# The last graph's attention: query blocks one by one, and one sum ahead of the last low part

### What does this kernel compute?

```python
x = layernorm(x + relu((adj @ x) @ W0) * mask(x))
q, k, v = x @ Wq.T + bq, x @ Wk.T + bk, x @ Wv.T + bv
weight = adj * exp(q @ k.T)
weight = weight / sum(weight, axis=2)
x = layernorm(x + weight @ v)
```

### What was edited?

The last attention runs all four key blocks of one query before the next query. VectorE makes the reciprocal and the sum of query 0 ahead of the low part of the last key block of the second half. For queries 2 and 3, aggregate, variance and power (GpSimd) are made for each query by itself; the statistics of query 2 go ahead of the shift of queries 0 and 1; each output waits for its own power alone.

```diff
@@ -437,17 +437,15 @@
                         reach(pe, vl_out, m, 2, 2)
 
                     reach(pe, exp_out, m, 4, half * BLOCKS + 2)
-                    for q, keys in ((2 * half, (0, 1)), (2 * half + 1, (0, 1)),
-                                    (2 * half, (2, 3)), (2 * half + 1, (2, 3))):
-                        for k in keys:
+                    for q in (2 * half, 2 * half + 1):
+                        for k in range(BLOCKS):
                             reach(pe, wgth_out, m, 4, half * BLOCKS + k + 1)
                             reach(pe, wgtl_out, m, 4, half * BLOCKS + k + 1)
                             for n, (st, mv) in enumerate(passes(wgt_h, wgt_l, v_h, v_l)):
                                 last = nc.tensor.matmul(psum[:, Q_BANK[q], 0:VCOLS], st[:, k, q * P:(q + 1) * P],
                                                         mv[:, k, :], start=(k == 0 and n == 0),
                                                         stop=(k == BLOCKS - 1 and n == 2))
-                        if k == BLOCKS - 1:
-                            last.then_inc(q_mm, 1)
+                        last.then_inc(q_mm, 1)
 
             def make_x1t(m, half):
                 if is_last(m):
@@ -687,7 +685,7 @@
                     nc.vector.reciprocal(rsum[:, q:q + 1], psum[:, Q_BANK[q], FEATURES:FEATURES + 1]).then_inc(rsum_out, 1)
 
             def add_attention(m, queries):
-                if queries[0] == 0:
+                if 0 in queries:
                     reach(dve, x1b_out, m, 1, 1)
                 for q in queries:
                     reach(dve, rsum_out, m, 4, q + 1)
@@ -709,6 +707,13 @@
                     blocks = slice(2 * pair, 2 * pair + 2)
                     reach(dve, mv2_out, m, 2, pair + 1)
                     nc.vector.tensor_scalar(var2[:, blocks], mv2[:, blocks, 1], EPS, None, ALU.add).then_inc(var2_out, 1)
+
+            def find_variance_of(m, q):
+
+                dve.drain()
+                nc.vector.bn_aggr(mv2[:, q, :], stats2[:, q, :]).then_inc(mv2_out, 1)
+                reach(dve, mv2_out, m, 2, q)
+                nc.vector.tensor_scalar(var2[:, q:q + 1], mv2[:, q:q + 1, 1], EPS, None, ALU.add).then_inc(var2_out, 1)
 
             def find_shift(m, pair):
                 blocks = slice(2 * pair, 2 * pair + 2)
@@ -764,15 +769,15 @@
                     for q in (2, 3):
                         invert_sums(m - 1, (q,))
                         add_attention(m - 1, (q,))
+                        sum_statistics(m - 1, (q,))
                         if q == 2:
                             find_shift(m - 1, 0)
-                        sum_statistics(m - 1, (q,))
-                    find_variances(m - 1, (1,))
-                    reach(dve, rstd2_out, m - 1, 2, 2)
+                        find_variance_of(m - 1, q)
                     reach_dma(dve, stored, m - 3)
-                    for k in (2, 3):
-                        nc.vector.tensor_scalar(yout[:, (m - 1) % 2, k, :], sums(m - 1)[:, k, :], mv2[:, k, 0:1],
-                                                rstd2[:, k:k + 1], ALU.subtract, ALU.mult).then_inc(norm_out_dve, 1)
+                    for q in (2, 3):
+                        reach(dve, rstd2_out, m - 1, 2, q)
+                        nc.vector.tensor_scalar(yout[:, (m - 1) % 2, q, :], sums(m - 1)[:, q, :], mv2[:, q, 0:1],
+                                                rstd2[:, q:q + 1], ALU.subtract, ALU.mult).then_inc(norm_out_dve, 1)
                 if is_first(m + 2):
                     for k in range(BLOCKS):
                         dve.wait_ge(x0_in[k], 16)
@@ -839,6 +844,10 @@
                                                     ALU.mult).then_inc(wgt_out, 1)
                             if k:
                                 split_half(half, k - 1)
+                        if half == 1:
+
+                            invert_sums(m, (0,))
+                            add_attention(m, (0,))
                         split_half(half, BLOCKS - 1)
                 elif now:
                     for k in range(BLOCKS):
@@ -854,10 +863,10 @@
                 if is_last(m + 1):
                     split_x1t(m + 1)
                 if is_last(m):
-                    for q in (0, 1):
-                        invert_sums(m, (q,))
-                        add_attention(m, (q,))
-                        sum_statistics(m, (q,))
+                    sum_statistics(m, (0,))
+                    invert_sums(m, (1,))
+                    add_attention(m, (1,))
+                    sum_statistics(m, (1,))
                 elif now:
 
                     reach(dve, norm_out, m - 1, 2, 2)
@@ -914,6 +923,12 @@
                 nc.gpsimd.tensor_tensor(rstd2[:, blocks], var2[:, blocks], neg_half[:, blocks],
                                         ALU.pow).then_inc(rstd2_out, 1)
 
+            def find_deviation_of(m, q):
+                reach(pool, var2_out, m, 2, q)
+                reach(pool, norm_out, m - 1, 2, 2)
+                nc.gpsimd.tensor_tensor(rstd2[:, q:q + 1], var2[:, q:q + 1], neg_half[:, q:q + 1],
+                                        ALU.pow).then_inc(rstd2_out, 1)
+
             def find_first_deviation(m, half):
                 blocks = slice(2 * half, 2 * half + 2)
                 reach(pool, var1_out, m, 2, half + 1)
@@ -945,9 +960,12 @@
                     find_first_deviation(m + 1, 0)
                     find_first_deviation(m + 1, 1)
                 if exists(m - 1):
-                    if not is_last(m - 1):
+                    if is_last(m - 1):
+                        find_deviation_of(m - 1, 2)
+                        find_deviation_of(m - 1, 3)
+                    else:
                         find_deviation(m - 1, 0)
-                    find_deviation(m - 1, 1)
+                        find_deviation(m - 1, 1)
                 if loads:
                     split_x(m + 2)
                     split_adj(m + 2, (3,))
```

### Where does the old version spend its time?

One profiled execution on the slowest core, in us unless ns is written; L12 is line 12 of the kernel. 1 busy time (PEld: TensorE's weight loads), 2 busy tenths in 40 slices (PEclk: granted clock), 3 DMA queues, 4 the chain that ended last, 5 costly groups with the idle time before them and its releaser, 6 DMA issues.

```text
span 433.7 us, 7566 instructions
## 1 busy us (share of the span) xinstructions
PE 424.5 (98%) x2688; PEld 384.5 (89%) x2688; DVE 349.6 (81%) x931; ACT 280.5 (65%) x569; POOL 193.7 (45%) x159
## 2 busy tenths in 40 slices
PE   7999999999999999999999999999999999999994
PEld 6889899898988989899898988989899898988993
DVE  4878598796969879698796969879698796969796
ACT  4685675767757586675767757586675767743673
POOL 3373454625436363454625436363454625432031
PEclk9999999999999999999999999999999999999998
DMA  7803106023060410506023060411506023010102
GB/s 258 276 37 109 38 2 193 3 66 129 2 195 2 122 73 36 159 0 195 2 72 123 0 196 0 138 59 44 153 0 195 0 72 123 2 50 1 51 0 98
DMA packets 15733, 35.49 MB, mean 82 GB/s; under 512 B 1744, under 2 KB 3024, under 8 KB 15696
## 3 DMA queue, kind: packets, MB, share of 16 engines
q1 hardware_dynamic: 15120, 34.48, 24.9%
q10 hardware_dynamic: 576, 0.52, 0.4%
HBM read 26.61 MB, written 8.39 MB: 81 GB/s over the span
## 4 chain that ended last, share of the span: by engine, by line
PE 92%; DVE 3%; issue 1%; DMA 1%; ACT 1%; POOL 0%; POOLq 0%; DVEq 0%; ACTq 0%
PE psum L428 20%; PE psum L355 19%; PE psum L331 19%; PE psum L317 10%; PE psum L412 10%; PE psum L282 7%; PE psum L286 3%; PE psum L461 3%; DMA adj<-in_adj_t 1%; DVE adj_l L781 1%; DVE wgt L838 0%; DVE wgt_l L830 0%; PE psum L263 0%; DVE x_h L779 0%; DVE y_l L798 0%
## 5 line engine op out<-in xcount | busy, mean ns | idle before, releaser
L905 POOL TENSOR_TENSOR adj_l<-adj,adj_h 128x512 fp32r<-128x512 f32 x56 | 72.2, 1302 | 117.1 <-ACT adj_h L545 117.1
L428 PE MATMUL psum<-v_l,wgt_h 128*128 128x258 f32 x240 | 67.7, 282 | 0.0
L428 PE MATMUL psum<-v_h,wgt_l 128*128 128x258 f32 x240 | 67.7, 282 | 0.0
L428 PE MATMUL psum<-v_h,wgt_h 128*128 128x258 f32 x240 | 67.6, 282 | 0.0
L938 POOL TENSOR_TENSOR x1b<-x,bv 128x1024 f32<-128x1024 f32 x16 | 38.2, 2389 | 52.3 <-DVE u L694 51.1
L681 DVE TENSOR_TENSOR t_l<-psum,t_h 128x512 fp32r<-128x512 f32 x32 | 22.1, 692 | 43.7 <-ACT t_h L549 43.7
L639 ACT ACTIVATE wgt<-psum,c_key 128x512 f32<-128x512 f32 x60 | 41.0, 682 | 21.6 <-PE psum L331 21.4
L617 ACT ACTIVATE wgt_h<-wgt 128x512 fp32r<-128x512 f32 x60 | 37.7, 628 | 16.2 <-DVE wgt L846 16.2
L355 PE MATMUL psum<-adj_h,x_h 128*128 128x512 f32 x120 | 47.7, 401 | 0.3 <-POOL x_l L925 0.3
L331 PE MATMUL psum<-x1t_l,y_h 128*128 128x512 f32 x120 | 46.9, 391 | 0.0
L355 PE MATMUL psum<-adj_l,x_h 128*128 128x512 f32 x120 | 46.4, 391 | 0.3 <-DVE adj_l L781 0.3
(11 more groups left out here) (115 smaller groups left out, 1190.5 us busy)
## 6 DMA issues: line engine op xcount, KB each, us to landing
adj<-in_adj_t SPq DMA_DIRECT2D x64, 256.0 KB, 5.3
xin<-in_x SPq DMA_DIRECT2D x15, 512.0 KB, 6.1
out<-yout SPq DMA_DIRECT2D x15, 512.0 KB, 3.0
xin<-in_x ACTq DMA_DIRECT2D x4, 128.0 KB, 5.8
wq_f<-in_wq_bq SPq DMA_DIRECT2D x1, 258.0 KB, 5.9
w_f<-in_w SPq DMA_DIRECT2D x1, 256.0 KB, 4.8
wk_f<-in_wk SPq DMA_DIRECT2D x1, 256.0 KB, 5.2
wv_f<-in_wv_t SPq DMA_DIRECT2D x1, 256.0 KB, 6.6
```

The source lines that it names most:

```text
L428: last = nc.tensor.matmul(psum[:, Q_BANK[q], 0:VCOLS], st[:, k, q * P:(q + 1) * P], mv[:, k, :], start=(k == 0 and n == 0), stop=(k == BLO ...
L905: nc.gpsimd.tensor_tensor(adj_l[:, k, :], adj[:, m % RING, k, :], as32(adj_h[:, k, :]), ALU.subtract).then_inc(adjl_out, 1)
```

### What were the times without the change?

| | |
|---|---|
| median of 3 runs | 435.65 us (435.56 to 435.97) |
| the profiled execution's own time | 435.7 us |
| its span in the profile | 433.7 us |
| mean granted TensorE clock | 0.997 of full speed |
| PE busy | 424.5 us, 98% |
| VectorE (DVE) busy | 349.6 us, 81% |
| ScalarE (ACT) busy | 280.5 us, 65% |
| GpSimd (POOL) busy | 193.7 us, 45% |
| PE busy from 428.00 to 433.70 us | 0.00 us |
| VectorE busy in the same stretch | 2.20 us |
| the last store, 128 KB, from issue to landing | 1.9 us (median of two) |

### Faster or slower?

About level: a run takes 0.15% less time than it did.

| | before | after |
|---|---|---|
| median | 435.58 us (435.27 to 436.51, 22 runs) | 434.87 us (434.72 to 435.54, 22 runs) |
| ratio of after to before | | 0.9985, 95% interval 0.9979 to 0.9991 |
| the profiled execution's own time and span | 435.7 and 433.7 us | 435.54 and 433.5 us |
| first matmul of the last attention | 421.50 us | 421.97 us |
| from there to the start of query 3's reciprocal | 6.49 us | 6.39 us |

The kernel is faster by 0.15% (0.09 to 0.21%). The spans of the two profiles differ by only 0.2 us, because the profiled execution after is the slowest of its 22: it reaches the last attention 0.47 us later than the profile before. The chains of waits show that most of this lag (0.46 us) exists at the very start, where GpSimd writes the first graph's last low part at 10.31 us before and at 10.77 us after.

What follows compares the result with a forecast made beforehand. The prediction took VectorE and GpSimd to set the end. About 0.1 us from one aggregate and 0.37 us from one output were given as -0.45 us: 435.65 less 0.45 is 435.2 us, range 434.9 to 435.6.

Steps and rivals of the forecast that it cites:

- The lead at the front: Last attention, VectorE: query 0's early sum fills a gap of some 0.25 us; queries 0 and 1 done about 0.3 us earlier.
- the later low part: VectorE's last low part, delayed about 0.45 us to 424.5; TensorE wants it near 425.4, so no stall.
- Query 2's own variance eats most of the lead: VectorE: query 2's aggregate and variance ahead of query 3's reciprocal use the lead up; it starts near 427.95, before 427.99.
- One aggregate and one output less behind the last statistics: Behind query 3's reciprocal: one aggregate saves about 0.1 us of 0.25, one output half of 0.74, or 0.37 us.
- The store: End of the kernel: the last store starts 0.45 us earlier and takes as long as before.
- The way to a slower end: Second half and tail: TensorE stalls and query 3's delay exceeds the output gain; 0.4 us slower, 436.05; slower by over 0.2%: 0.04.
- the second drain with the extra small instructions: Ahead of query 3, part of the slower case: they delay query 3 by more than the output gains; no separate size.

### Why was the prediction right in direction and short in size?

The forecast was 435.2 us, 0.45 us less than the 435.65 it started from, in a range of 434.9 to 435.6. The measured ratio, 0.9985 (0.9979 to 0.9991), makes 435.0 us of 435.65, or -0.65 us, inside the range; the median of the runs after is 434.87 us, 0.03 us under its lower edge. The direction was right and the size about two thirds of the measured one. The measured interval is 0.39 to 0.91 us and holds the forecast's 0.45; that the forecast was short is read from the traces.

**The main cause.** The tail of the program, counted from the last attention's first matmul to the end of the last store's issue, shrank from 10.20 to 9.53 us. Two gains of similar size make it up. With the order of the keys and query 0's early sum alone the tail lost 0.37 us; with the new end alone (query 2's statistics ahead of the shift, and a variance, a power and an output for each of queries 2 and 3) it lost 0.28 us; the sum is 0.65 of 0.67.

**The lead at the front: right, and a little larger than forecast.** The prediction said that query 0, complete 12 matmuls before the second half, could be summed in a gap of VectorE, that the later low part would not stall TensorE, and that VectorE would get through queries 0 and 1 about 0.3 us earlier. Measured from the first attention matmul, query 2's reciprocal went from 5.19 to 4.81 us, 0.38 us earlier, and TensorE's matmuls stayed 0.12 us apart. The two edits need each other: in the changed kernel with the keys in the old order VectorE idled 0.35 us for query 0 and the tail grew by 0.46 us; with the keys in the new order but query 0's sum behind the last low part, the tail grew by 0.37 us (9.53 to 9.90).

**Query 2's own variance eats most of the lead: right, but not priced.** The prediction let query 3's reciprocal start practically as before (0.04 us earlier) and gave no figure for what stands ahead of it; it started 0.10 us earlier. With the new end and no lead it started 0.28 us later than before. That 0.28 us is a balance. Before, VectorE idled 0.20 us in front of the shift, which waited for GpSimd's power; the change puts query 2's statistics there, and the idle time is gone. From the start of query 2's sum to that of query 3's reciprocal the time grew from 1.09 to 1.39 us. Query 2's aggregate and variance cost some 0.44 us of VectorE by estimate (from the shift to query 3's reciprocal 0.52 us, where a shift alone hands on after 0.08 us), so the statistics in the idle time gave back some 0.14 us. No run moved the statistics alone, so this split is read from the traces and not shown by experiment.

**One aggregate and one output less behind the last statistics: right in size.** Expected 0.1 and 0.37 us. From query 3's reciprocal to its power the time fell from 1.73 to 1.66 us; from the start of the power to the end of the last output from 1.47 to 1.12 us. Together 0.42 us. The one output less is 0.33 of it and not half of 0.74, since the two outputs overlapped (0.41 us for one, 0.74 us for both).

**The store: the step that failed.** The prediction said that the last store would start earlier by the gain and take as long as before. It left out the issue of the store. When the outputs of queries 2 and 3 end 0.33 us apart, the issuer is still at the first store as the second becomes ready: the second issue starts 0.07 us after its output's end and takes 0.43 us. After the change the outputs end 0.86 us apart, and the last issue starts 0.03 us after its output and takes 0.33 us. From the last output's end to the end of its issue that is 0.15 us less (0.51 to 0.36). With both outputs of the changed kernel put back behind the last power this time was 0.52 us again. In all seven kernels profiled the pattern is the same: a last issue of 0.43 us in the three whose outputs end 0.33 us apart, and of 0.33 us in the four whose outputs end 0.86 us apart. Behind the issue nothing changed: 2.0 us to the span's end in all seven. The Trainium skill, Perfetto Trace Analysis, section Summary: the profiler window per engine type, says that the profiled window of such an issue covers the wait for the descriptor generator's lock, the generation and the semaphore push. A longer window of the second of two close issues (0.43 against 0.33 us) would fit a wait for that lock; no run here shows the lock itself.

The account is then -0.10 (reciprocal), -0.07 (to the power), -0.35 (to the last output) and -0.15 (issue), -0.67 us in all. The forecast added up 0.10 and 0.37 us, which is 0.47, and gave it as 0.45; the reciprocal's 0.04 us, which it named itself, was not in the sum. Against it the store's 0.15 us and the reciprocal's 0.10 us were missing, and the terms for the aggregate and the output were 0.05 us too large.

**The way to a slower end did not come.** It named two causes: a stall of TensorE by the later low part, and the second drain with the extra small instructions. After the change the low part ends at 424.97 us in the profile, and TensorE's order wants it nine matmuls into the second half, at 425.92. The extra instructions did delay query 3, by 0.28 us with the new end alone, but the rest of the tail then shrank by 0.56 us. The drain shows no cost of its own: the single aggregates start 0.07 and 0.09 us after the end of the instruction ahead of them, where the pair of before started 0.07 us after it.

### What carries over to other kernels?

In the last few microseconds, follow the chain through the issue of the last store: two stores that become ready 0.33 us apart cost 0.15 us more than two that are 0.86 us apart. Work for an early block belongs in a gap of the engine on the chain only if the block is complete there; check the producer's order together with the consumer's. Splitting a paired step for the last blocks pays only if what follows is split too: with query 0 summed early, separate variances and powers whose outputs both waited for the last power gave a tail 0.15 us longer (9.98 us) than shared ones (9.83 us). For effects of 0.1% compare stretches of traces from a common late event: the last attention began at moments up to 0.73 us apart in the seven profiles, more than the whole effect.

### What did the runs show of the hardware?

- Query 3's power (GpSimd, 128x1) shows 0.67 or 0.68 us in the four kernels in which VectorE wrote query 2's output beside it, and 0.55 us in the one in which that output waited. Query 2's power, beside a sum that reads PSUM, shows 0.55 us in all five. Only part of it reached the chain: from the power's start to the start of the output that waits for it 0.71 us with the overlap, 0.66 us without, so 0.05 us. The Trainium skill, SBUF — State Buffer, section Who interferes with whom, says that VectorE and GpSimd share one pair of ports, that a `tensor_scalar` can take both in its two-port modes, and that the later instruction then blocks. The trace agrees as far as the power was the longer for it, 0.67 against 0.55 us (GpSimd's spans in the profile are rough); the output was not, 0.41 us with and without. It gives no sign of a two-port mode: the low part, a `TENSOR_TENSOR` of the same 256 columns, took 0.42 us. What they share stays open.
- A power of one column costs little less than one of two: 0.69 us for 128x2 before and 0.55 us for 128x1 undisturbed, and from the power's start to the output's start 0.73 and 0.66 us.
- In query order the 48 matmuls of the last attention start over 5.64 us, in the old order over 5.59 us, from the first start to the last (5.64 in the four profiles of query order, 5.58 to 5.59 in the three of the old order). It cost nothing at the end: with the new end and no early sum, query 3's reciprocal started at 6.76 us in query order and at 6.77 us in the old order.
